# A selective-scan kernel: TensorE's projections ahead of its sums, ScalarE's two decays side by side, and a new table of places

### Which function is being tuned?

```python
xz = einsum('btc,ec->bte', xr, W_in); xc, z = split(xz, 2)
xc = silu(causal_conv4(xc, conv_w) + conv_b)
dt_in, Bm, Cm = x_dbl = einsum('btd,ed->bte', xc, W_xproj)    # 16, 16, 16
dt = softplus(einsum('btr,dr->btd', dt_in, W_dt) + b_dt)
h_t[d, s] = exp(dt * A[d, s]) * h_(t-1)[d, s] + dt * xc * Bm[s]   # the scan over t
y[d] = sum over s of h_t[d, s] * Cm[s]
y = (y + xc * D_skip) * silu(z)
out = rms_norm(einsum('btd,cd->btc', y, W_out)) * ln_w + res
```

### Which lines change?

TensorE now takes a pair's projection and output pieces before the sums of that pair, where it took the sums first. ScalarE makes both decays of a pair before any side work, where the side work of the even unit stood between them. `POOL_PAIRS` goes from ten pairs to nine, so in each step one more product is VectorE's. The tables of places are shifted by one or two units in most entries.

```diff
--- before.py
+++ after.py
@@ -56,27 +56,27 @@
 
 
 XC_PE = (0, 8, 17, 25)
-CONV_PE = (3, 11, 20, 28)
-Z_PE = (36, 38, 52, 57)
+CONV_PE = (3, 11, 20, 30)
+Z_PE = (36, 38, 52, 59)
 Z_BANK = (1, 1, 1, 0)
-XD_PE = 38
-DT_PE = (43, 45, 50, 54)
+XD_PE = 36
+DT_PE = (43, 45, 50, 55)
 OUT_PE = (5, 13, 21, 29)
 XC_ACT = (5, 13, 22, 30)
-CONV_ACT = (11, 19, 28, 36)
+CONV_ACT = (11, 19, 27, 36)
 NORM_ACT = (0, 1)
-RT_ACT = (50, 52)
+RT_ACT = (51, 52)
 ZSILU_ACT = 20
-SILU_ACT = 38
-Z_ACT = (41, 43, 57, 62)
+SILU_ACT = 37
+Z_ACT = (40, 43, 57, 62)
 XD_ACT = 45
-DT_ACT = (47, 49, 54, 58)
-OUT_ACT = (11, 19, 27, 35)
-DT_DVE = (48, 50, 55, 59)
-OUT_DVE = (12, 20, 28, 36)
-DT_POOL = (53, 55, 4, 8)
-U_POOL = (54, 57, 6, 10)
-YG_ACT = (36, 37, 4, 5)
+DT_ACT = (46, 49, 54, 59)
+OUT_ACT = (11, 18, 26, 35)
+DT_DVE = (46, 49, 54, 58)
+OUT_DVE = (10, 19, 27, 37)
+DT_POOL = (52, 54, 3, 8)
+U_POOL = (55, 58, 5, 11)
+YG_ACT = (37, 37, 4, 6)
 
 
 def part(starts, v, parts):
@@ -95,7 +95,7 @@
 SLOTS = 4
 
 
-POOL_PAIRS = (1, 4, 7, 10, 13, 18, 20, 23, 26, 29)
+POOL_PAIRS = (1, 7, 10, 14, 18, 20, 23, 26, 29)
 NP = len(POOL_PAIRS)
 ND = PAIRS - NP
 
@@ -678,15 +678,16 @@
 
                 for w in range(PAIRS):
                     half, s = divmod(w, NS)
-                    if s > 1:
-                        sums(n, w)
                     for v in (2 * w, 2 * w + 1):
                         if proj:
                             project(v, n + 1, 1 - q, -1 if g is None else g + 1, False)
                         if outp:
                             output(v, n - 1, 1 - q)
-                    if w == 0 and outp:
-                        turn_back(n - 1, 1 - q, 1)
+                    if s > 1:
+                        sums(n, w)
+                    elif w == 0:
+                        if outp:
+                            turn_back(n - 1, 1 - q, 1)
                     elif w == NS:
                         turn_back(n, q, 0)
                     elif s == 1:
@@ -849,6 +850,7 @@
                         v, k = 2 * w + kk, 2 * half + kk
                         nc.scalar.activation(hbank[:, w % 2, kk, :], dt_sb[:, q, k, :], ACT.Exp,
                                              scale=amat[:, k, s:s + 1]).then_inc(s_da, 1)
+                    for v in (2 * w, 2 * w + 1):
                         for k in steps(YG_ACT, v):
                             if k < 2:
                                 copy_back(n, q, k)
```

### Where does the old version spend its time?

One profiled execution on the slowest core, in us unless ns is written; L12 is line 12 of the kernel. 1 busy time (PEld: TensorE's weight loads), 2 busy tenths in 40 slices (PEclk: granted clock), 3 DMA queues, 4 the chain that ended last, 5 costly groups with the idle time before them and its releaser, 6 DMA issues.

```text
span 22027.1 us, 210912 instructions
## 1 busy us (share of the span) xinstructions
PE 13167.0 (60%) x56992; PEld 9011.7 (41%) x56992; DVE 17017.5 (77%) x12449; ACT 12188.6 (55%) x17826; POOL 14123.6 (64%) x7108
## 2 busy tenths in 40 slices
PE   4646646466464664646646466464664646646466
PEld 2434434344343443434424344243443434424344
DVE  7777777777777777777777777777777777777777
ACT  5555555555555555555555555555555555555555
POOL 4747747477474774747747477474774747747477
PEclk7878878788787887878878788787887878878788
DMA  2323323233232332323423234232342323423233
GB/s 83 124 82 125 129 79 124 83 125 129 78 124 85 124 129 77 125 85 124 130 76 125 84 124 131 76 125 83 124 132 76 125 83 125 132 77 122 85 126 122
DMA packets 1366120, 2376.86 MB, mean 108 GB/s; under 512 B 145766, under 2 KB 278758, under 8 KB 1364726
## 3 DMA queue, kind: packets, MB, share of 16 engines
q1 hardware_dynamic: 1364742, 2361.00, 33.3%
HBM read 2284.14 MB, written 76.28 MB: 107 GB/s over the span
## 4 chain that ended last, share of the span: by engine, by line
POOL 50%; issue 45%; PE 3%; ACT 1%; POOLq 1%; DVE 1%; DMA 0%; ACTq 0%; DVEq 0%; SPq 0%
POOL drive L947 34%; POOL prod L937 10%; POOL arena L919 3%; POOL arena L913 2%; PE psum L555 1%; POOL xT L963 1%; PE psum L547 1%; POOLq L946 0%; PE psum L566 0%; POOL arena L922 0%; ACT raw L762 0%; ACT psum L779 0%; ACT arena L775 0%; ACT arena L786 0%; ACT arena L776 0%
## 5 line engine op out<-in xcount | busy, mean ns | idle before, releaser
L947 POOL TENSOR_TENSOR drive<-arena 128x1024 f32<-128x1024 f32 x4096 | 9630.3, 2358 | 3666.6 <-DVE prod L1112 1976.4
L662 PE MATMUL psum<-ident,prod 128*128 128x128 f32 x32768 | 5575.3, 337 | 4585.4 <-DVE prod L1126 4486.7
L1112 DVE TENSOR_TENSOR_SCAN psum<-psum,drive 128x1024 f32<-128x1024 f32 x2816 | 6451.4, 2291 | 2249.0 <-ACT psum L850 1931.5
L850 ACT ACTIVATE psum<-arena,amat 128x512 f32<-128x512 f32 x8192 | 5376.7, 683 | 4413.7 <-DVE prod L1126 3855.7
L662 PEld LDWEIGHTS psum<-ident,prod 128*128 128x128 f32 x32768 | 4927.6, 177 | 5927.0 <-DVE prod L1126 5554.0
L1112 DVE TENSOR_TENSOR_SCAN prod<-psum,drive 128x1024 f32<-128x1024 f32 x1280 | 2923.4, 2284 | 1247.5 <-ACT psum L850 969.8
L1126 DVE TENSOR_TENSOR prod<-psum,arena 128x1024 f32<-128x1024 f32 x2816 | 3439.8, 1222 | 254.2
L937 POOL TENSOR_TENSOR prod<-prod,arena 128x1024 f32<-128x1024 f32 x1280 | 3013.1, 2354 | 0.0
L555 PE MATMUL psum<-raw,cdiag 128*128 128x512 f32 x4096 | 2189.7, 645 | 498.3 <-ACT raw L762 498.3
L963 POOL TENSOR_TENSOR xT<-xT,arena 128x512 f32<-128x512 f32 x256 | 314.4, 1276 | 3374.0 <-DVE arena L1049 3374.0
L1036 DVE CUSTOM_DVE_ANT_0 arena<-arena 128x4096 f32<-128x4096 f32 x512 | 2226.3, 4420 | 63.4 <-ACT arena L740 63.4
(11 more groups left out here) (108 smaller groups left out, 13253.9 us busy)
## 6 DMA issues: line engine op xcount, KB each, us to landing
arena<-bc_rows SPq DMA_DIRECT2D x8192, 256.0 KB, 3.5
arena<-x SPq DMA_DIRECT2D x256, 256.0 KB, 6.6
arena<-x_rows SPq DMA_DIRECT2D x128, 512.0 KB, 4.5
out<-osb SPq DMA_DIRECT2D x256, 256.0 KB, 3.8
bc_rows<-arena SPq DMA_DIRECT2D x128, 64.0 KB, 2.8
x_rows<-arena SPq DMA_DIRECT2D x128, 4.0 KB
win<-win_t SPq DMA_DIRECT2D x1, 1024.0 KB
wout<-wout_t SPq DMA_DIRECT2D x1, 512.0 KB
```

The lines of the kernel that those rows point to most:

```text
L662: last = nc.tensor.matmul(ybank[:, kk, m * P:(m + 1) * P], prod[:, w % SLOTS, kk, m * P:(m + 1) * P], ident[:], start=False, stop=(w % NS ...
L850: nc.scalar.activation(hbank[:, w % 2, kk, :], dt_sb[:, q, k, :], ACT.Exp, scale=amat[:, k, s:s + 1]).then_inc(s_da, 1)
L947: nc.gpsimd.tensor_tensor(drive[:, w % 2, :, :], u_sb[:, q, 2 * half:2 * half + 2, :], b_sb[:, w % 4:w % 4 + 1, :].to_broadcast([P, 2, GT] ...
L1112: nc.vector.tensor_tensor_scan(wide(state), wide(decay), wide(drive[:, w % 2, :, :]), 0.0, ALU.mult, ALU.add).then_inc(s_h, 1)
```

### How fast was the old version?

| what | value |
|---|---|
| median of 3 runs | 22031.01 us (22016.81 to 22033.58) |
| the profiled execution | 22028.99 us, span 22027.1 us |
| VectorE busy | 17017.5 us, 77% of the span |
| GpSimd busy | 14123.6 us, 64% |
| TensorE matmuls busy | 13167.0 us, 60% |
| ScalarE busy | 12188.6 us, 55% |
| mean granted TensorE clock | 0.79 |

### What did the forecast say?

The prediction took a loop of ScalarE's decays, VectorE's scan and product, and the decay buffer's release to bound the steps. It summed 22031 - 1450 + 156 = 20737 us, predicting 20740 us, range 20050 to 21650 us.

### What happened to the run time?

The edit saved 12.8% of the run time.

The changed kernel takes 19213.17 us in the median of four runs (19207.43 to 19221.47), against 22025.14 us for the kernel before, also of four (22016.81 to 22033.58): a ratio of 0.8724, with a 95% interval of 0.8708 to 0.8739.

A forecast was written before the change was run, and what follows sets the result against it.

The forecast's parts named there:

- What VectorE loses, it loses mostly to late decays: VectorE before its scans: of 2249.0 + 1247.5 us idle, a late decay of ScalarE ended 2901 us.
- Close to full: VectorE in the steps: claimed to have little room left, losing time mostly to decays that come late.
- About half of the 2901 us of late decays goes: VectorE's waits for ScalarE's decays: freeing TensorE's projections and pairing the decays removes about half, -1450 us.
- the other half: Late decays expected to stay, of 2901 us: put down to table loads, the dt chain and the two-deep buffers.
- one sum for both orders: TensorE's and ScalarE's lists: both links taken out together were given -1450 us, with no separate shares.
- One product per step moves to VectorE and adds 156 us: VectorE's products: 128 more at 1.222 us each, 156 us added where time is short.
- GpSimd was taken not to be the limit: GpSimd's products: it loses 128 x 2.354 us, claimed to bring nothing since GpSimd did not limit the time.
- The strongest way to a slower kernel: TensorE's projections wait for ScalarE's evacuations, sums stuck behind, product slots free late: about 22740 us; chance of slower 0.08.

### Why was the prediction right in direction and mechanism, and too small by half?

**The main cause.** For each pair of units ScalarE makes two decays, VectorE scans with them and multiplies, and TensorE's sums add the product to the output. TensorE's sums stood at the head of each pair and waited there for that pair's product, with projections behind them that were ready to run. ScalarE's side work, which copies the projections' results, waited for them, the next decays waited behind the side work, and VectorE, the fullest engine, waited for the decays. With the projections ahead of the sums and nothing else changed, the kernel took 20303.42 us instead of 22028.12 us, 1725 us of the 2812 us in all; late decays (VectorE's idle time before its scans that a decay ended) cost 1285 us instead of 2901 us. With everything changed but this order, it took 20960.13 us instead of 19213.17 us. Made alone it brings 1725 us, undone alone it costs 1747 us.

**What VectorE loses, it loses mostly to late decays: right.** Its idle time before scans fell by 2945 us, and its busy time rose by 92 us, which accounts for the span's fall of 2818 us to within 35 us. Late decays alone gave 2621 us of it; the rest is 240 us of late drives (GpSimd's input to the scan) and 80 us for which the profile shows no cause. "Close to full" in the steps, as the forecast had it, VectorE was not, though: in 800 us of steps it was busy 77% before (617.3 us) and 95% after (757.1 us), so there was room for more than the forecast took.

**About half of the 2901 us of late decays goes: the step that failed.** This term was forecast as 1450 us and measured 2621 us, nine tenths of it. TensorE's order alone already took 1616.5 us. The forecast left the other half to table loads, the chain of activations that makes dt, and the two-deep buffers, and no row stood behind that:
- The table loads belong to SiLUs of a whole group, which with a load on either side take 4.5 us of ScalarE, before as after. They stood between the two decays of a pair and stand behind both now, where the scan and product of that pair fill the time (at one SiLU 3.14 us of VectorE's waiting became 1.09 us). Added up over the run, the first scans behind the 240 SiLUs stood 764.5 us for their decays before, 714.4 us with TensorE's order alone and 279.4 us in the changed kernel. So this term was 764.5 us, not most of 1450 us, and more than half of it went too, by the other parts.
- The late decays away from the SiLUs were the other 2136.8 us. TensorE's order alone brought them to 570.4 us, and all parts together to 1.3 us. The dt chain's share was among them: ScalarE stood 846.2 us for dt's matmuls and stands 37.2 us now, and the chain's own activations, which are all still there, hold up next to no decay any more.
- The two-deep buffers have the same depth in both kernels, and whatever they cost in late decays lies within the 280.7 us that are left.

The other parts also did more than the forecast gave them. ScalarE's order put back alone cost 504 us, the old tables alone 534 us. The forecast had one sum for both orders, and no term for the tables.

**One product per step moves to VectorE and adds 156 us: the size of the work was right, its effect on the time had the wrong sign in the changed kernel.** The products' busy time rose by 160 us (3439.8 to 3600.0 us). But with the list of ten GpSimd pairs put back the changed kernel took 19404.38 us, 191 us more. The step behind the error is that GpSimd was taken not to be the limit: once most late decays are gone, GpSimd with ten pairs is as full as VectorE (739.49 and 739.68 us busy in 800 us of steps), and scans wait 400 us for drives instead of 247 us and 383 us for decays instead of 281 us. An engine that looked 64% busy in the page became the second limit as soon as the first one gave way. That run also moved one pair back to its old place, and the two were not separated.

**The strongest way to a slower kernel: its first half came true, and its second did not.** The forecast's rival was that TensorE, stuck in the projections behind ScalarE's copies, holds up the sums, so that product slots come free late. With the new order alone, TensorE's weight loads for the side projections waited for those copies 2226.6 us in the run, against 891.1 us before: 1046.3 us at the convolution (704.2 before), 607.7 us at dt's pieces and 309.0 us at z's, where there was no such wait before, and 263.6 us at the input projection (186.9 before). So the wait more than doubled, and the time fell all the same; hardly a slot came late: VectorE's scans stood 3.1 us for the sums in the whole run (1.6 us before), and its idle time before products was 254.4 us (254.2 us before). In the changed kernel the wait is 1449.8 us.

**What was not separated.** TensorE's mean granted clock rose with the change, from 0.790 to 0.828 of full speed (0.819 with the new order alone), and a matmul of the sums went from 337 to 309 ns. No run held the clock while changing the order. In one step of the kernel before, the granted clock was 0.61 of full speed, a mix of the two levels 1.2 and 2.4 GHz, from 2019.4 to 2022.4 us, right after TensorE had stood 3.36 us for the product, and 16 matmuls of the sums took 3.15 us; at 2028.11 us, after it had worked without a break from 2019.48 us on, it was at 2.4 GHz, and 16 took 1.91 us. By these two, an estimate of the clock's part there is 1.2 us of the 5.83 us that ScalarE then stood for z's matmuls, which came behind the slow sums. As an upper estimate for the run: with the new order alone TensorE's matmuls were busy 512 us less (13167.0 to 12655.2 us) and its weight loads, which overlap them, 599 us less (9011.7 to 8413.1 us). Even if both lay wholly on the path, they would be 1110 of the 1725 us, so the clock alone doesn't explain the gain; how much of it came by way of the clock is open.

**Queues in order, and the price of a table load.** In the trace of the kernel before, z's matmuls stood behind sums that waited 3.36 us for a product, and ScalarE's decays behind a z copy that waited 5.83 us for those matmuls. The Trainium skill says in "PSUM — Partial Sum Buffer", section "Engine vs sequencer instructions", that ScalarE, VectorE and GpSimd work strictly first in, first out and that matmuls start in program order. The trace agrees. A table load is 1.28 us in the changed kernel, and the next activation starts 0.02 us behind it (load at 1779.11 us, SiLU at 1780.41 us), so a switch costs 1.30 us. The Trainium skill's "ScalarE: Activation LUTs", section "What ACT_TABLE_LOAD costs", gives 1283 ns for a load and about 2.66 us for a switch with its drain. The load agrees; for the switch the measurement decides.

### What carries over to other kernels?

On an engine that works its list in order, place work that is ready ahead of work that waits for the slowest engine's newest result, and place what feeds the slowest engine ahead of side work that may wait. Before giving half of an idle time to "other causes", read from the timeline what ends each gap, and add it up: here 764.5 of 2901 us stood behind SiLUs with their table loads, and nearly all of the rest went. When the first limit is removed, work out the next one at the new pace, not from the old shares, and don't move a waiting piece in a list without asking which piece will wait in its place.

### What did the runs show that I had not expected?

Four parts that act on one chain nearly added up: put back one at a time they cost 2976 us together, and the whole gain is 2812 us. With TensorE's sums put back ahead of its projections, taking ScalarE's first three output pieces one pair later shrank ScalarE's wait for the output by 752 us and changed the time by 15 us (20960.13 to 20945.13 us), with 460 us of the wait back at the convolution, in a kernel where waits of that kind are the main cost: the total of such waits is no measure of the time they cost. TensorE's waits for ScalarE's copies more than doubled with the change that gained most. And with ten GpSimd pairs in place of nine, the changed kernel gave 94 us less work to its fullest engine and was 191 us slower.
